# A 3x3 convolution of four images: single images with split operands in place of image pairs with block-diagonal weights

### Which function is being tuned?

```python
def _L2_conv_ref(x, weight, bias):          # x: (4, 64, 64, 64), weight: (64, 64, 3, 3)
    ...
        xb = jnp.abs(x).reshape(N, C, H // TILE, TILE, W // TILE, TILE)      # TILE = 32
        active = xb.max(axis=(1, 3, 5)) > THRESHOLD                          # 1e-06
        ...
    x_sp = x * _tile_mask(x)
    y = jax.lax.conv_general_dilated(x_sp, weight, window_strides=(1, 1), padding=((1, 1), (1, 1)), dimension_numbers=('NCHW', 'OIHW', 'NCHW'))
    return y + bias[None, :, None, None]
...
    x = x + _L2_conv_ref(_ln_c(x), L2_conv_weight, L2_conv_bias)
```

### What was edited?

Each of the 32 chunks is now of one image. Planes and weights become float32r. An image's values are rounded into the first 64 partitions (by ScalarE), and what the rounding left goes into the other 64 (by VectorE); the weights' rounded part stands in columns 0 to 63, their remainder in columns 64 to 127, both in each half of the rows. So one product makes two half sums of one image on 128 partitions. The transposes back become products with two stacked 64x64 identities, which turn and add the halves. The planes are filled in two halves: units of the second pair are turned between the products of batches 4 to 7, scaled by GpSimd. GpSimd zeroes only the margins. ScalarE takes over the squares and the store of X. Loops are unrolled.

```diff
+    FR = mybir.dt.float32r
+    HALF = TILES // PAIRS
+    BATCHES = PAIRS * Q * 2
...
-        planes = sb("c_planes", [P, PAIRS, Q, PADH, PADH], F32)
-        weight = sb("c_weight", [P, K3, P], F32)
+        planes = sb("c_planes", [P, B, Q, PADH, PADH], FR)
+        blocks, weight = sb("c_blocks", [P, K3, P], F32), sb("c_weight", [P, K3, P], FR)
...
+        back = ctx.enter_context(nc.psum_tensor("c_back", [P, 2, 2, BANK], F32))
+        both = sb("c_both", [P, C], F32)
+        small = turned[:, 1, 0:3 * P].rearrange("p (n k) -> p n k", k=P)
...
+        def units_in(b):
+            return range(BANDS + 2 * (b - 4), BANDS + 2 * (b - 3)) if 4 <= b < 8 else ()
...
-            pool.memset(planes[:], 0.0).then_inc(planes_zero, 1)
+            for b in range(B):
+                for margin in (planes[:, b, :, 0:PADH:PADH - 1, :], planes[:, b, :, 1:1 + HH, 0:PADH:PADH - 1]):
+                    pool.memset(margin.bitcast(F32), 0.0).then_inc(margins_set, 1)
+            pool.wait_ge(masked, 2)
+            for g in range(ln.GROUPS // 2, ln.GROUPS):
+                ln.scale_group(pool, g)
...
+            def low(u):
                 for i in range(2):
+                    dve.wait_ge(high_ready, 2 * u + i + 1)
+                    dve.tensor_tensor(unit_planes(half_rows(1), u, i), unit_turned(u, i),
+                                      unit_planes(half_rows(0), u, i).bitcast(F32), ALU.subtract).then_inc(low_ready, 1)
+            def halves(b):
+                dve.wait_ge(back_ready, 2 * b + 2)
+                if b >= 2:
+                    dve.wait_ge(x_stored, b - 1)
+                got = back[:, b % 2, :, 0:4 * C].rearrange("p i (g c) -> p g i c", g=4)
+                dve.tensor_tensor(sum_x[b % 2][:], batch_of(tiles, b), got, ALU.add).then_inc(x_ready, 1)
+            def centre(b):
+                dve.wait_ge(x_ready, b + 1)
+                dve.tensor_reduce(total[:], sum_x[b % 2][:], AX_X, ALU.add).then_inc(total_ready, 1)
...
+                dve.tensor_scalar(mean[:], total[:], 1.0 / C, None, ALU.mult).then_inc(mean_ready, 1)
...
+                dve.tensor_tensor(batch_of(next_tiles, b), sum_x[b % 2][:], spread(mean), ALU.subtract).then_inc(centred_ready, 1)
+            def variance(b):
...
+                dve.tensor_reduce(square_sum[:], squares[b % 2][:], AX_X, ALU.add).then_inc(square_sum_ready, 1)
+                dve.wait_ge(square_sum_ready, b + 1)
+                dve.tensor_tensor(chunk_tiles(variances, *part_of(b)), square_sum[:], share[:], ALU.mult).then_inc(var_set, 1)
...
+            for g in range(4):
+                ln.sum_group(dve, g)
+            dve.memset(share[:], 1.0 / C).then_inc(share_set, 1)
+            ln.variance(dve, 0)
+            ln.variance(dve, 1)
+            largest_of(0, 0)
+            ln.variance(dve, 2)
+            ln.variance(dve, 3)
+            ln.add_eps(dve, 0)
+            largest_of(0, 1)
+            ln.sum_group(dve, 4)
+            dve.wait_ge(const_in, 48)
+            dve.memset(bias[C:P, :], 0.0).then_inc(bias_set, 1)
+            dve.wait_ge(weight_set, 2)
+            for i in range(2):
+                dve.tensor_tensor(weight[half_rows(i), :, C:P], blocks[half_rows(i), :, half_rows(i)],
+                                  weight[half_rows(i), :, 0:C].bitcast(F32), ALU.subtract).then_inc(weight_low_set, 1)
+            ln.invert(dve, 0)
+            largest_scaled(0)
+            ln.sum_group(dve, 5)
+            take_by_tile(0)
+            ln.sum_group(dve, 6)
+            make_mask(0)
+            ln.sum_group(dve, 7)
+            apply_mask(0)
             dve.wait_ge(masked, 1)
+            for g in range(4):
+                ln.scale_group(dve, g)
+                if g:
+                    low(2 * g - 2)
+                    low(2 * g - 1)
+            low(6)
+            low(7)
+            for g in range(4, 8):
+                ln.variance(dve, g)
+            ln.add_eps(dve, 1)
+            for b in range(BATCHES):
+                for u in units_in(b):
+                    low(u)
+                if b == 3:
+                    apply_mask(1)
+                halves(b)
+                centre(b)
+                if b:
+                    variance(b - 1)
+                if b == 0:
+                    largest_of(1, 0)
+                    largest_of(1, 1)
+                    ln.invert(dve, 1)
+                    largest_scaled(1)
+                if b == 1:
+                    take_by_tile(1)
+                if b == 2:
+                    make_mask(1)
+            variance(BATCHES - 1)
...
+            def high(u):
+                act.wait_ge(turned_ready, u + 1)
+                for i in range(2):
+                    act.activation(unit_planes(half_rows(0), u, i), unit_turned(u, i), ACT.Copy).then_inc(high_ready, 1)
+            def y_out(n):
+                act.wait_ge(conv_ready, n + 1)
+                if n >= 2:
+                    act.wait_ge(back_ready, n - 1)
+                act.activation(y_ch[:, n % 2, :], conv[:, n % 2, :], ACT.Identity, bias=bias[:, 0:1]).then_inc(y_ch_ready, 1)
+            def store_x(b):
+                act.wait_ge(x_ready, b + 1)
+                act.activation(batch_of(tiles, b), sum_x[b % 2][:], ACT.Copy).then_inc(x_stored, 1)
+            def square(b):
+                act.wait_ge(centred_ready, b + 1)
...
+                act.activation(squares[b % 2][:], batch_of(next_tiles, b), ACT.Square).then_inc(squares_ready, 1)
...
+            for i in range(2):
+                act.activation(both[half_rows(i), :], k.ident[half_rows(i), half_rows(i)], ACT.Copy).then_inc(both_set, 1)
...
+            def convolve(n):
+                s, q, r = part_of(n // 2)
+                if n >= 2:
+                    pe.wait_ge(y_ch_ready, n - 1)
+                for t in range(K3):
+                    y, x = q // 2 + t // 3 - 1, q % 2 + t % 3 - 1
+                    window = planes[:, 2 * s + n % 2, y % 2 * 2 + x % 2, 1 + y // 2 + 16 * r:17 + y // 2 + 16 * r,
+                                    1 + x // 2:1 + x // 2 + HH]
+                    mm = pe.matmul(conv[:, n % 2, :], weight[:, t, :], window, start=(t == 0), stop=(t == K3 - 1))
+                mm.then_inc(conv_ready, 1)
+            def turn_back(n):
+                b = n // 2
+                pe.wait_ge(y_ch_ready, n + 1)
+                if b >= 2:
+                    pe.wait_ge(x_ready, b - 1)
                 for g in range(4):
-                    mm = pe.transpose(back[:, r, g * P:(g + 1) * P], y_ch[:, r, g * P:(g + 1) * P], k.ident[:])
+                    mm = pe.matmul(back[:, b % 2, n % 2, g * C:(g + 1) * C], y_ch[:, n % 2, g * P:(g + 1) * P], both[:],
+                                   start=True, stop=True)
                 mm.then_inc(back_ready, 1)
...
+            turn_largest(0)
+            turn_by_tile(0)
+            spread_mask(0)
+            for u in range(BANDS):
+                turn_unit(u)
+            pe.wait_ge(weight_low_set, 2)
+            pe.wait_ge(both_set, 2)
+            pe.wait_ge(margins_set, 2 * B)
+            pe.wait_ge(low_ready, 2 * BANDS)
+            for b in range(BATCHES):
+                if b == BATCHES // 2:
+                    pe.wait_ge(low_ready, 2 * UNITS)
+                convolve(2 * b)
+                if b:
+                    turn_back(2 * b - 1)
+                for u in units_in(b):
+                    turn_unit(u)
+                convolve(2 * b + 1)
+                turn_back(2 * b)
+                if b == 1:
+                    turn_largest(1)
+                if b == 2:
+                    turn_by_tile(1)
+                if b == 3:
+                    spread_mask(1)
+            turn_back(2 * BATCHES - 1)
```

More of the change, by code:

```diff
@@ L129, in scalar_squares @@
-            act.wait_ge(centred_ready, g + 1)
-            act.activation(cols(n.normed, g), cols(n.centred, g), ACT.Square).then_inc(squares_ready, 1)
+                average(act, g + 2)
+            square(act, g)
             if g == HALF + 1:
-                deviations(0)
+                deviations(act, 0)
         if evacuate:
             evacuate(0)
-        deviations(1)
+        deviations(act, 1)
         if evacuate:
             evacuate(1)
-    def vector_rstd(dve, scale=None):
[L141 to L163, removed]
@@ new lines, in variance, with add_eps, invert @@
+    def variance(dve, g):
+        dve.wait_ge(squares_ready, g + 1)
+        dve.tensor_reduce(stat(var, g), cols(n.normed, g), AX_X, ALU.add).then_inc(var_ready, 1)
+    def add_eps(dve, h):
+        dve.wait_ge(var_ready, (h + 1) * HALF)
+        dve.tensor_scalar(half_of(vare, h), half_of(var, h), 1.0 / C, eps, ALU.mult, ALU.add).then_inc(vare_ready, 1)
+    def invert(dve, h):
+        dve.wait_ge(std_ready, h + 1)
+        dve.reciprocal(half_of(n.rstd, h), half_of(std, h)).then_inc(rstd_ready, 1)
+        dve.wait_ge(rstd_ready, h + 1)
@@ new lines, in vector_rstd, with scale_group @@
+    def vector_rstd(dve, scale=None):
+        for g in range(HALF):
```

(140 more changed lines are left out.)

85 lines of the change are left out of this document (43 added, 42 removed).

### What did one profiled run look like?

How to read it: one execution, slowest core, us unless ns; L and a number is a source line. 1 busy time by engine, 2 the same in 40 slices (tenths; PEclk the granted TensorE clock), 3 DMA queues, 4 the chain that set the end, 5 groups by cost and what they waited for, 6 DMA issues and landing times. The chain is left out here.

```text
span 3655.6 us, 44875 instructions
## 1 busy us (share of the span) xinstructions
PE 3032.2 (83%) x16295; PEld 1936.5 (53%) x16295; DVE 2248.1 (61%) x3429; ACT 1174.7 (32%) x1717; POOL 1375.5 (38%) x1292
## 2 busy tenths in 40 slices
PE   5688888888888888877954985699999999999986
PEld 3376777777777777754633443244444444444444
DVE  4656666666666666658856455666666666666643
ACT  4011111111111111125532113555555455554443
POOL 2377777777777777729932001000000000000000
PEclk7888888887878787879986997699999999999998
DMA  4653333333333333310020011000000000000012
GB/s 122 141 142 105 105 104 104 104 105 104 104 105 105 104 104 105 105 47 0 0 54 7 0 32 26 0 1 1 1 1 1 1 1 1 1 1 1 1 22 79
DMA packets 147442, 195.99 MB, mean 54 GB/s; under 512 B 93540, under 2 KB 106822, under 8 KB 146823
## 3 DMA queue, kind: packets, MB, share of 16 engines
q0 software_dynamic: 55296, 151.07, 14.4%
q1 hardware_dynamic: 92039, 43.43, 5.1%
HBM read 172.90 MB, written 21.50 MB: 53 GB/s over the span
## 5 line engine op out<-in xcount | busy, mean ns | idle before, releaser
L711 POOL DMA_INDIRECT g_corners<-corner_table,g_index x1152 | 1096.8, 952 | 439.4 <-issue 350.6
L877 PE MATMUL g_turned<-ident,g_weighted 128*128 128x128 f32 (+1 forms) x5120 | 805.9, 330 | 156.8 <-DVE g_weighted L728 156.7
L877 PEld LDWEIGHTS g_turned<-ident,g_weighted 128*128 128x128 f32 (+1 forms) x5120 | 772.9, 233 | 224.9 <-DVE g_weighted L728 186.5
L1936 DVE TENSOR_REDUCE a_piece_max<-a_pieces 128x1 f32<-128x1024 f32 x492 | 601.9, 1223 | 359.1 <-PE a_pieces L1755 356.6
L1904 ACT ACTIVATE a_probs<-a_scores 128x1024 f32<-128x1024 f32 x512 | 503.2, 1020 | 581.1 <-PE a_scores L1831 580.6
L728 DVE TENSOR_TENSOR g_weighted<-g_corners,g_weight_now 128x2304 f32<-128x2304 f32 x128 | 327.0, 2555 | 306.9 <-DMA g_corners<-corner_table,g_index 297.7
L1787 PE MATMUL a_outs<-a_probs,a_value 128*64 128x512 f32 x2048 | 495.7, 605 | 0.0
L928 ACT ACTIVATE g_sample_t<-g_turned 128x512 f32<-128x512 f32 x128 | 76.4, 597 | 947.2 <-PE g_turned L877 947.2
L1741 POOL COPY a_value<-layer_normed 128x1008 f32<-128x1008 f32 x8 | 8.2, 1026 | 974.7 <-PE a_outs L1787 954.5
L1828 PE MATMUL a_scores<-a_query_hh,a_key 128*128 128x512 f32 x1024 | 318.3, 431 | 3.7 <-DVE a_query_hh L1947 1.9
L885 PE MATMUL g_product<-g_w_conv,g_sample_t 128*128 128x64 f32 (+1 forms) x1280 | 187.8, 284 | 107.7 <-ACT g_sample_t L930 107.7
(11 more groups left out here) (326 smaller groups left out, 3325.5 us busy)
## 6 DMA issues: line engine op xcount, KB each, us to landing
g_corners<-corner_table,g_index POOLq DMA_INDIRECT x1152, 2.8
corner_table<-deform_normed SPq DMA_DIRECT2D x256, 64.0 KB, 1.8
e_w<-in_L_ffn_weight_dram SPq DMA_DIRECT2D x3, 2080.0 KB
load_x<-in_x_dram SPq DMA_DIRECT2D x4, 1024.0 KB, 7.3
out_dram<-store_x SPq DMA_DIRECT2D x16, 256.0 KB, 2.0
e_sel<-in_sel_dram SPq DMA_DIRECT2D x3, 512.0 KB
w_proj<-in_proj_dram SPq DMA_DIRECT2D x1, 768.0 KB, 5.1
c_weight<-in_conv_w_dram SPq DMA_DIRECT2D x1, 576.0 KB
```

Source lines behind the costliest of these rows:

```text
L711: pool.indirect_dma_start(corners[r][:, t].rearrange("p k c -> p (k c)"), None, rows[s], bass.IndirectOffsetOnAxis(ap=index_now[r][:, t:t ...
L877: mm = pe.matmul(turned[0:part, h * P:(h + 1) * P], weighted[s % 2][:, n, at], k.ident[:], start=(n == 0), stop=(n == 3))
L1936: dve.tensor_reduce(piece_max[:, a, h:h + 1], banks.rearrange("p e q -> p (e q)"), AX_X, ALU.max, negate=True).then_inc(done, 1)
```

### How long did it take before?

| what | value |
| --- | --- |
| time, median of 3 | 3655.86 us (3655.72 to 3665.82) |
| the profiled execution, its time and its span | 3657.37 us, 3655.6 us |
| the stage of the masked convolution, first sum to last variance | 1975.42 to 2175.02 us |
| 1970 to 1990 us: busy PE, DVE, ACT, POOL | 3.27, 18.17, 8.02, 12.85 us |
| 1990 to 2010 us: busy PE, DVE, ACT, POOL | 0.00, 19.50, 3.26, 9.81 us |
| 2010 to 2030 us: busy PE, DVE, ACT; granted clock | 13.23, 11.36, 10.38 us; 0.74 |
| 2030 to 2172 us: busy PE, DVE, ACT; granted clock | 133.04, 63.22, 11.20 us; 0.99 |
| one 128x512 operation of VectorE in the chunks (sum, reduce, subtract, square) | 686 to 692 ns |
| one 128x512 bias step of ScalarE | 687 ns |

### Did it help?

Run time went down by 0.92%.

The changed kernel takes 3623.17 us (median of five, 3622.01 to 3629.56) against 3655.98 us, a ratio of 0.9908 with a 95% interval of 0.9894 to 0.9923: faster by 0.8 to 1.1%, 32.8 us between the medians. 3611 us had been forecast, with a range of 3592 to 3634 us.

A forecast was written before the change was run, and what follows sets the result against it. The prediction took VectorE to bound the layer up to the first product and TensorE the part after it. Savings of 27 + 14 + 4 = 45 us from 3655.98 us gave 3611 us, range 3592 to 3634 us.

The forecast's parts named there:

- Float32r products over padded planes at 0.24 us each: Second part, TensorE: 288 float32r products at 0.24 us take 69 us, where 144 float32 products took 125.3 us.
- Products back at about 34 us: Way back on TensorE: 64 transposes of 10.0 us become 128 float32 products, 256 records at 0.138 us, some 34 us.
- A way to a slower kernel: Padded planes: float32r records keep 0.435 us, products stay at 125 us plus 34 us back; near 3668 us; slower: 0.04.
- 114 forecast: Second part of the layer, from the first product: together about 114 us, 27 less than about 141 us.
- one wait of some 6 us: Batch 0: TensorE stands some 6 us, waiting to turn the second pair's maxima, which VectorE makes in 8.87 / 2 us.
- the turning, where 4 had been forecast: Second part, TensorE: half of the units are turned inside it, about 4 us more.
- VectorE has time to spare: Second part: VectorE needs about 3.1 us per batch where TensorE needs 6.5.
- about 41 forecast: Before the first product: one pair normed, plus 16 VectorE remainders of 11 us; about 41 us, 14 less than 55.4.
- About 141 us: Second part before the change: about 141 us from the first product, with TensorE busy almost throughout.
- 4 us at the end: End of the layer: last batch's chain follows no other on VectorE, squares run on ScalarE; some 4 us less.
- the 27 us forecast for the middle: Second part of the layer: about 114 us in place of about 141, so 27 us less.
- the 45 us: Whole layer: the forecast gain, 27 in the second part + 14 in the beginning + 4 at the end.

### Why was the prediction right in direction and too large in size?

**The main cause.** The kernel became faster because a float32r product costs about a quarter of a float32 product, so that twice as many of them still take less time. A smaller part, 11.0 of the 27.3 us that the layer gave, is the shorter beginning and end, which do not hang on that. With planes and weights put back to float32, and nothing else changed, the kernel took 3789.46 us instead of 3623.17, and the layer 336.3 us instead of 172.3, with a beginning of 48.6 and an end of 4.1 us as in the changed kernel; a chunk of nine products became 5.55 us longer, 0.616 us for each. On TensorE the products fell from 125.3 us to 83.6 busy us, and the way back rose from 10.0 to 32.2. The "FP8 and Floating Point Precision" page of the Trainium skill, section "TensorE Precision Notes", says that a true float32 product is four passes through the array. The traces agree nearly: a chunk of nine products needs about 2.08 us in float32r (3.08 less 1.00 for the way back), thus 0.23 us each, and 0.23 + 0.616 = 0.85 us in float32, 3.7 times as much.

**What was forecast rightly.** Float32r products over padded planes at 0.24 us each: about 0.23 in a steady run of chunks. (The attention's rows that gave this price were taken for the same shape; half of them have 64 rows instead of 128.) Products back at about 34 us: 32.2. A way to a slower kernel, products that keep float32's price over these planes, had been given a small chance; it did not happen.

**The middle part: 119.5 us, 114 forecast.** The forecast let VectorE cost TensorE one wait of some 6 us, for the maxima of the second pair, and put every other wait and the clock at nothing; that is the step that failed. At the steady distance of 3.08 us the 32 chunks need 98.7 us, so 20.8 us are waits, lower clock and the turning of the second pair. By the distances between the starts of all chunks these are 6.6 us for the maxima (4.45 us of wait, the rest lower clock behind it), 2.9 us in the first two chunks, which ran at a granted clock of 0.57 of full speed, 3.9 us for the wait ahead of the second pair and the slow chunk behind it, 2.4 us for two other requests of the mask, and 5.1 us for the turning, where 4 had been forecast. With VectorE's maxima moved ahead of the first batch, into a gap, the sixth chunk came 6.8 us sooner, one and a half times the wait of 4.45 us, and the whole part took 111.7 us. That VectorE has time to spare is true (47.2 us before its sums of the products back), but it did not help: VectorE was busy for 45.2 of the first pair's 67.6 us, and TensorE still waited for single steps. With transposes back and a second addition on VectorE, TensorE had about 14 us less to do in 32 chunks; the second pair's chunks gained 6.0 us and the first pair's lost 1.1, as TensorE's waits for the maxima, for the two other requests and ahead of the second pair each grew by 1.1 to 1.2 us.

**The beginning: 48.6 us, about 41 forecast.** The step that failed is to take the beginning for VectorE's own operations. It left out that the rounding of the first units on ScalarE stands in its queue behind the squares of all groups, and behind GpSimd's margins, though the first units need neither; with the margins zeroed ahead of the centring and the last squares put behind the rounding the beginning took 45.1 us. It also left out that some of VectorE's operations took longer while GpSimd centred: 2.35 us for the second remainder of the weights, where the first took 0.75, and 3.85 us instead of 2.46 for the first two scalings. That GpSimd is the cause of these 3.0 us is not tested by a run.

**The end counted twice.** "About 141 us" for the part before, up to 2172 us, already held 5 us of the two last chains on VectorE; these were counted again as 4 us at the end. Up to the last transpose back the part was 135.8 us long. The end itself was right, 4.2 us less. So the 27 us forecast for the middle were some 22 by its own terms.

So of the 45 us the layer gave 27.3: 16.3 in the middle instead of 27, 6.8 in the beginning instead of 14, and 4.2 at the end instead of 4. The medians differ by 32.8 us; in which layer the remaining 5.5 us lie is not shown. The other layers differ by as much between executions, and the second expert layer was 3.0 to 5.5 us shorter in all four kernels with float32r products than in the two with float32. That the kernel came nearer to the forecast than the layer is owed to these 5.5 us, which nothing in the prediction accounts for: that much is luck.

### What carries over to other kernels?

Splitting an operand into a rounded part and its remainder pays where the cheaper product is more than as many times cheaper as there are more products: here twice the products at about a quarter of the price, and the products back that add the two halves take more than a third of the gain on TensorE at the steady pace (32.2 less 10.0 us, of 125.3 less 288 x 0.231 us). Once a bound engine becomes faster, its waits for small steps of another engine grow in its place; look, in each engine's queue, for work that stands ahead of a step that is waited for and could as well stand behind it. Where an engine's idle time is counted as room, ask also whether each step is ready when another engine asks for it: VectorE was idle for a third of the first pair's stretch, and TensorE waited for it all the same. And an engine with less to do in one stretch can enter the next at a lower clock, as TensorE did in the first two chunks.

### What did the hardware show beyond the forecast?

A short wait of TensorE cost more than its length. After 4.45 us without work the granted clock of the stretch was 0.64, and nine products took 4.19 us at a granted clock of 0.50 (2046.71 to 2050.70 us), the next nine 2.44 us at 1.00 (2051.67 to 2053.94 us). A wait of 2.22 us ahead of the second pair was followed by nine products in 3.88 us in the changed kernel, and by nine in 2.46 us in the kernel that makes the maxima ahead of the first batch; so a wait of this length did not lower the clock each time. After 1.15 us of waiting for the mask it was the other way about, 2.45 us in the changed kernel and 3.63 with the maxima made early. That the clock has two levels, 1.2 and 2.4 GHz, and follows how busy TensorE has been is what the Trainium skill says in "TensorE: Matmul & The Clock Gate", section "What's actually happening". The trace agrees with 0.50 and 1.00 over these two chunks.

Two of VectorE's operations became much longer while GpSimd scaled the second pair (2063.71 to 2071.20 us): a subtraction of 128x512 whose median is 0.69 us, and a mean of 128x8 just ahead of it whose median is 0.17.

```profile
2068.07 1.29 DVE L1579 TENSOR_SCALAR c_next_mean<-c_next_total 128x8 f32<-128x8 f32 x1
2069.40 2.35 DVE L1581 TENSOR_TENSOR layer_normed<-c_sum_x,c_next_mean 128x512 f32<-128x512 f32 x1
```

The sum with the products back, whose second input is in PSUM, took 0.69 us as ever in that stretch. With GpSimd's four scalings taken as equally long (an estimate, 7.49 / 4 us), the third ended at 2069.33 and the fourth at 2071.20 us: the mean ended 0.03 us and the subtraction 0.55 us behind the end of one. The Trainium skill, "SBUF — State Buffer", section "SBUF: two separate sides", says that VectorE and GpSimd share one pair of ports, which one of them holds for a whole instruction, and that VectorE needs it where it reads two inputs from SBUF while GpSimd reads SBUF too, or runs in a mode that uses two ports. The subtraction, with both inputs in SBUF, agrees at 2.35 us. The mean has one input; no run here shows which mode it took.
